# Mixing products in column tiles with a column of ones beside v, and row rounding on GpSimd, in an eight-stage network of one core

**Trace summary.** How to read it: one execution, slowest core, us unless ns; L and a number is a source line. 1 busy time by engine, 2 the same in 40 slices (tenths; PEclk the granted TensorE clock), 3 DMA queues, 4 the chain that set the end, 5 groups by cost and what they waited for, 6 DMA issues and landing times. The chain is left out here.

```text
span 4070.8 us, 70687 instructions
## 1 busy us (share of the span) xinstructions
PE 3267.7 (80%) x27254; PEld 2520.8 (62%) x27254; DVE 2768.3 (68%) x5034; ACT 1742.5 (43%) x2418; POOL 696.9 (17%) x511
## 2 busy tenths in 40 slices
PE   6999998288839988995967989866778888627996
PEld 5777776288826766765754555544546666526996
DVE  5777774268747766675666787877778898774553
ACT  2766673044405544552003333326645555402442
POOL 0000000434451001101003545440011010011010
PEclk8999996589969999996988999988989999758998
DMA  2000000365420000000001000000000000000001
GB/s 83 1 1 1 1 1 1 105 210 200 166 59 2 2 2 10 2 2 21 0 0 42 1 1 0 0 0 0 0 12 2 1 2 2 1 0 26 10 5 37
DMA packets 47433, 103.11 MB, mean 25 GB/s; under 512 B 12853, under 2 KB 32036, under 8 KB 40740
## 3 DMA queue, kind: packets, MB, share of 16 engines
q1 hardware_dynamic: 39288, 86.46, 6.4%
q0 software_dynamic: 7904, 13.29, 1.1%
HBM read 80.68 MB, written 19.01 MB: 24 GB/s over the span
## 5 line engine op out<-in xcount | busy, mean ns | idle before, releaser
L2434 POOL TENSOR_TENSOR gla_taken<-gla_state,gla_qt 128x456 f32<-128x456 f32 x256 | 278.6, 1100 | 280.2 <-DVE gla_state L2665 191.0
L2665 DVE TENSOR_TENSOR_SCAN gla_state<-gla_at,gla_ps 128x460 f32<-128x460 f32 x256 | 267.9, 1095 | 32.3 <-DVE gla_rows L2621 8.0
L2502 PE MATMUL gla_po<-gla_taken,gla_place 128*128 128x456 f32 x512 | 242.5, 557 | 0.0
L2493 PEld LDWEIGHTS gla_ps<-ident,gla_wide 115*128 115x128 f32 x1024 | 116.6, 144 | 153.1 <-issue 84.4
L535 PE MATMUL rff_pa<-rff_cosines 128*114 128x114 f32 x1024 | 200.1, 278 | 5.2 <-ACT rff_cosines L607 5.2
L2083 PE MATMUL top_py<-top_w,top_zt 128*114 x768 | 180.2, 397 | 23.1 <-DVE top_w L2099 23.1
L1362 PE MATMUL xmoe_py<-xmoe_w,xmoe_inner 128*114 128x256 f32 x1536 | 192.5, 281 | 1.2 <-DVE xmoe_inner L1390 1.2
L601 ACT ACTIVATE rff_size<-rff_less,rff_br 128x912 f32<-128x912 f32 x128 | 134.4, 1050 | 137.2 <-DVE rff_less L690 136.5
L1362 PEld LDWEIGHTS xmoe_py<-xmoe_w,xmoe_inner 128*114 128x114 f32 x1536 | 189.2, 176 | 4.9 <-issue 1.2
L535 PE MATMUL rff_pa<-rff_sines 128*114 128x114 f32 x1024 | 190.8, 269 | 0.0
L1390 DVE TENSOR_TENSOR xmoe_inner<-xmoe_inner 128x912 fp32r<-128x912 f32 x64 | 70.9, 1108 | 175.5 <-ACT xmoe_inner L1380 175.5
(11 more groups left out here) (595 smaller groups left out, 8553.9 us busy)
## 6 DMA issues: line engine op xcount, KB each, us to landing
blocks_w<-in_top_w SPq DMA_DIRECT2D x44, 1024.0 KB, 6.6
top_xd<-first_zero SPq DMA_DIRECT2D x1, 5632.0 KB, 18.4
blocks_x<-top_xd SPq DMA_DIRECT2D x22, 256.0 KB, 4.2
top_yd<-blocks_y POOLq DMA_DIRECT2D x22, 256.0 KB, 4.2
xmoe_w<-in_xmoe_w SPq DMA_DIRECT2D x16, 256.0 KB, 2.8
out<-resid SPq DMA_DIRECT2D x1, 3648.0 KB
patches<-in_patches SPq DMA_DIRECT2D x8, 444.0 KB, 6.7
blocks_b<-in_top_b SPq DMA_DIRECT2D x22, 128.0 KB, 3.5
```

What stands on the lines that cost most here:

```text
L2434: pool.tensor_tensor(taken[:, w % 4], state[:, w % 4, :, 1:], qt[:, q, w // DH], ALU.mult).then_inc(taken_ready, 1)
L2493: last = pe.transpose(ps[:, w % 4, j * L:(j + 1) * L], wide[:L, w % 4, j, :], c.ident[:L, :L])
L2502: pe.matmul(po[:, m, :N], place[:, e, :], taken[:, w % 4].rearrange("p j t -> p (j t)"), start=e == 0, stop=e == DH - 1).then_inc(o_sum, 1)
L2665: dve.tensor_tensor_scan(state[:, w % 4].rearrange("p j t -> p (j t)"), at[:, q, w // DH].rearrange("p j t -> p (j t)"), ps[:, w % 4, :G * ...
```

**Starting point.**

| what | us or share |
|---|---|
| time, median of three runs (4063.74 to 4072.82) | 4071.9 |
| profiled execution: its own time, its span | 4072.45, 4070.8 |
| granted TensorE clock, mean | 0.896 |
| TensorE busy, VectorE busy | 3267.7 (80%), 2768.3 (68%) |
| ScalarE busy, GpSimd busy | 1742.5 (43%), 696.9 (17%) |
| random features: first to last mix starts | 92.4 to 671.7 |
| differential: first to last mix starts | 2995.4 to 3524.7 |
| differential: 64 maxima, 64 copies of the mix | 131.4, 29.1 |

**Task.**

```
# random features (16 heads of 16, 128 features, so 256 waves)
qf, kf = phi(q), phi(k)                       # [cos, sin] of t @ Wr + br
Kv  = einsum('bnhf,bnhd->bhfd', kf, v)
z   = 1.0 / (einsum('bnhf,bhf->bnh', qf, kf.sum(axis=1)) + 1e-06)
out = einsum('bnhf,bhfd->bnhd', qf, Kv) * z[..., None]
y   = out @ Wp.T + bp
# softmax attentions: ternary ("tern"), grouped and causal ("gqa"), differential ("diff")
attn = softmax(q k^T * scale)                 # 16 maps a sequence; diff has 32
ctx  = attn @ v                               # diff: (map 1 - lambda * map 2) @ v, then a norm a head
y    = ctx @ Wo.T
# ternary network
xq = round(x * 127 / max|x|)                  # a row's own scale
```

**Patch.** Random features: v with its one is padded to 32 columns and becomes the loaded weight, and `pair` is moved, so that the four sequences of a head go to four column tiles; the result (channels on the partitions) is copied by ScalarE and turned by TensorE in four more steps (m0 to m3) of the shared bank. VectorE divides out of PSUM, a quarter of the heads at a time. All sixteen places for steps are taken. Softmax attentions: v has a column of ones and zeros up to 32 columns beside it, the pass with `one` is gone, each of the four mixes of a round has 114 columns of its own in the bank, and four transposes turn them back instead of three; the rows of the output weights are put in the new order on the host. Ternary network: the rounding of a group's rows moves from ScalarE to GpSimd.

```diff
+SLOTS = ("z0", "z1", "q0", "m3", "q1", "k0", "k1", "m0", "o0", "o1", "v0", "m1", "v1", "y0", "y1", "m2")
...
-        v1 = c.sb(st, "rff_v1", [P, 2, G, H, DH + 1])
+        v1 = c.sb(st, "rff_v1", [P, 2, G, H, ROWS])                       # ROWS = 32
...  # TensorE, step of the shared bank
+                    if x[0] == "m":
+                        pe.wait_ge(mix_kept, 4 * g + k + 1)
+                        for n in range(4):
+                            last = pe.transpose(px[:T, 0, n * P:(n + 1) * P], mixed[:, n * T:(n + 1) * T], c.ident[:])
...  # TensorE, mix of one head
-                    if h % 4 == 0:
-                        pe.wait_ge(mix_ready, 4 * g + h // 4 + 1)
+                    if h % 4 == 0 and 4 * g + h // 4:
+                        pe.wait_ge(mix_kept, 4 * g + h // 4)
                     for j in range(G):
-                        at = (DH + 1) * (G * (h % 4) + j)
-                        last = pe.matmul(pg[:T, 0, at:at + DH + 1], pair[:T, h % 2, j * T:(j + 1) * T],
-                                         v1[:T, parity, j, h, :], start=True, stop=True)
+                        last = pe.matmul(pg[ROWS * j:ROWS * (j + 1), 0, h % 4 * T:(h % 4 + 1) * T],
+                                         v1[:T, parity, j, h, :], pair[:T, h % 2, j * T:(j + 1) * T],
+                                         start=True, stop=True)
...  # ScalarE: after Abs of heads 6, 10, 14 and of head 2 of the next group
+                def keep_mix(g, n):
+                    act.wait_ge(mix_sum, H * g + 4 * n + 3 + 3)
+                    act.activation(mixed[:], pg[:, 0, :N], ACT.Copy).then_inc(mix_kept, 1)
...  # VectorE
+                    if x[0] == "m":
+                        turned = px[:T, 0, :].rearrange("p (h j d) -> p h j d", h=4, j=G)
+                        link.after(dve.tensor_scalar(inverse[:T], turned[:, :, :, DH], 1e-6 * RFF, None, ALU.add))
+                        link.after(dve.reciprocal(inverse[:T], inverse[:T]))
+                        dve.tensor_tensor(o[:T, parity]...[:, 4 * k:4 * k + 4], turned[:, :, :, 0:DH],
+                                          inverse[:T]...to_broadcast([T, 4, G, DH]), ALU.mult).then_inc(step_done, 1)
-                def keep_mix(g, q):
-                    dve.tensor_copy(mixed[:T, 4 * q:4 * q + 4]..., pg[:T, 0, :4 * G * (DH + 1)]).then_inc(mix_ready, 1)
-                def divide(link, g, parity):    # tensor_scalar, reciprocal, tensor_tensor over all 16 heads
...  # softmax attentions, TensorE
-                        pe.matmul(po[rows, 0, part * T:(part + 1) * T],
-                                  vz[:T, parity, j, v:v + 2, :].rearrange("p a d -> p (a d)"),
-                                  pt[:T, n % 2, 4 * x + quarter, :], start=x == 0, stop=False)
-                    for quarter in range(4):
-                        rows = slice(QUARTER * quarter, QUARTER * (quarter + 1))
-                        last = pe.matmul(po[rows, 0, 2 * T:3 * T], one[:T, QUARTER - 1 - x:2 * QUARTER - 1 - x],
-                                         pt[:T, n % 2, 4 * x + quarter, :], start=False, stop=x == 3)
+                        last = pe.matmul(po[rows, 0, x * T:(x + 1) * T],
+                                         vz[:T, parity, j, head // (H // s.kv), :],
+                                         pt[:T, n % 2, 4 * x + quarter, :], start=True, stop=True)
...
-                    for part in range(3):
-                        last = pe.transpose(po[:T, 0, part * P:(part + 1) * P], mixed[:, part * T:(part + 1) * T],
+                    for x in range(4):
+                        last = pe.transpose(po[:T, 0, x * P:(x + 1) * P], mixed[:, x * T:(x + 1) * T],
                                             c.ident[:])
...
-                    act.activation(mixed[:], po[:, 0, :3 * T], ACT.Copy).then_inc(mix_kept, 1)
+                    act.activation(mixed[:], po[:, 0, :N], ACT.Copy).then_inc(mix_kept, 1)      # N = 456
...  # ternary network: taken out of ScalarE's program, where it stood at the third sequence of a group
+            @block.gpsimd
+                def round_rows(g):
+                    pool.wait_ge(grid_ready, g + 1)
+                    for j in range(G):
+                        last = pool.tensor_scalar(zr[:T, j, :], z[:T, j, :], grid[:T, j:j + 1], ROUND,
+                                                  ALU.mult, ALU.add)
+                    last.then_inc(x_ready, 1)
```

More of the change, by code:

```diff
@@ L389, with slot_steps @@
 ROWS = 32
+SLOTS = ("z0", "z1", "q0", "m3", "q1", "k0", "k1", "m0", "o0", "o1", "v0", "m1", "v1", "y0", "y1", "m2")
+def slot_steps():
+    plan, count = {}, len(NEXT)
+    for g in range(NG):
+        for h, x in enumerate(SLOTS):
+            of = g + 1 if x in NEXT else g - 1 if x in LAST or x == "m3" else g
+            if 0 <= of < NG:
+                plan[g, h] = x, of, count
+                count += 1
+    return plan, count
+SLOT_PLAN, AFTER_SLOTS = slot_steps()
 def query_block(s):
@@ L437, in random_feature_attention @@
         pair = c.sb(st, "rff_pair", [P, 2, N])
-        mixed = c.sb(st, "rff_mixed", [P, H, G, DH + 1])
-        inverse = c.sb(st, "rff_inverse", [P, H, G])
+        mixed = c.sb(st, "rff_mixed", [P, N])
+        inverse = c.sb(st, "rff_inverse", [P, 4, G])
         o = c.sb(st, "rff_o", [P, 2, G, D])
@@ L447, in random_feature_attention @@
         (w_in, wr_in, cleared, fixed, prep_s, z_ready, step_sum, step_done, angle_sum, less_ready,
-         size_ready, waves_ready, pair_sum, pair_ready, mix_sum, mix_ready, o_ready, link_s) = c.sems(
+         size_ready, waves_ready, pair_sum, pair_ready, mix_sum, mix_kept, link_s) = c.sems(
             "w_in wr_in cleared fixed prep z_ready step_sum step_done angle_sum less_ready "
-            "size_ready waves_ready pair_sum pair_ready mix_sum mix_ready o_ready link", "rff")
+            "size_ready waves_ready pair_sum pair_ready mix_sum mix_kept link", "rff")
         def bank_of(count):
@@ L455, in bank_of, with carried @@
             return steps_bank if n == SPREAD - 1 else pp[:, n:n + 1]
[L457 to L461, removed]
+        def carried(g, h):
+            return [SLOT_PLAN[g, h]] if (g, h) in SLOT_PLAN else []
         with nc.Block() as block:
@@ L495, in step @@
                         pe.wait_ge(z_ready, g + 1)
-                    if x == "o0":
-                        pe.wait_ge(o_ready, g + 1)
-                    if x[0] in "zo":
+                    if x[0] == "m":
+                        pe.wait_ge(mix_kept, 4 * g + k + 1)
+                        for n in range(4):
+                            last = pe.transpose(px[:T, 0, n * P:(n + 1) * P], mixed[:, n * T:(n + 1) * T], c.ident[:])
+                    elif x[0] in "zo":
                         src = z if x[0] == "z" else o[:, q]
@@ L560, in group @@
                         pairs(H * g + h, h)
-                        for x, count in carried(part, h):
-                            step(x, g - 1 if x in LAST else g + 1, 1 - q, first_step(g, part) + count)
+                        for x, of, count in carried(g, h):
+                            step(x, of, of % 2, count)
                 for count, x in enumerate(NEXT):
@@ L577, in _ @@
                     mix(NG - 1, 1, h)
-                for count, x in enumerate(LAST):
-                    step(x, NG - 1, 1, BEFORE_LAST + count)
+                for count, x in enumerate(("m3",) + LAST):
+                    step(x, NG - 1, 1, AFTER_SLOTS + count)
             @block.scalar
@@ L602, in group @@
                                        scale=-1.0).then_inc(size_ready, 1)
+                        if h % 4 == 2 and h >= 6:
+                            keep_mix(g, h // 4 - 1)
+                        if h == 2 and part != "first":
+                            keep_mix(g - 1, H // 4 - 1)
                         act.wait_ge(pair_sum, r + 1)
@@ L609, in group @@
                         if h:
-                            for x, count in carried(part, h - 1):
-                                read(x, g - 1 if x in LAST else g + 1, 1 - q, first_step(g, part) + count)
+                            for x, of, count in carried(g, h - 1):
+                                read(x, of, of % 2, count)
                 for count, x in enumerate(NEXT):
@@ L619, in _ @@
                 group(NG - 1, 1, "last")
-                for count, x in enumerate(LAST):
-                    read(x, NG - 1, 1, BEFORE_LAST + count)
+                keep_mix(NG - 1, H // 4 - 1)
+                for count, x in enumerate(("m3",) + LAST):
+                    read(x, NG - 1, 1, AFTER_SLOTS + count)
             @block.vector
@@ L626, in _ @@
                 dve.memset(v1[:, :, :, :, DH:DH + 1], 1.0)
+                dve.memset(v1[:, :, :, :, DH + 1:ROWS], 0.0)
                 dve.memset(quarter[:], math.pi / 2)
@@ L639, in _ @@
                 dve.sem_inc(pair_ready, 2)
-                dve.sem_inc(mix_ready, 1)
                 def read(link, x, g, parity, count, px=steps_bank):
```

(83 more changed lines are left out.)

10 lines of the change are left out of this document (removed).

**After the run.** The edit saved 2.4% of the run time.

The kernel after the change takes 3972.84 us (median of four runs, 3960.56 to 3977.59), beside 4072.05 us before: the ratio is 0.9756, with a 95% interval of 0.9731 to 0.9782. The forecast was 3952 us. The profiled execution took 3960.56 us, the fastest of the four; its span is 3959.0 us against 4070.8, so the traces differ by 112 us where the medians differ by 99.

The account below looks back on a forecast made before the run. The prediction took TensorE to bound the random features and, mostly, ternary and grouped attention. Its terms, 58 + 36 + 22 + 4 = 120 us, gave 3952 us, with a range of 3918 to 3988.

Parts of the forecast that it names:

- 58 for the random features: Random features: 83 us saved on mixes, 16 us spent on turning steps, a few waits returning; 58 us taken.
- Random features are bound by TensorE: Random features: TensorE sets the time, busy 99.99 of 100 us at full clock, against VectorE's 73.84.
- The new mix saves 0.65 us a head, 83 us: Random features: a head's four mixes, about 0.85 us, drop to 0.20; 83 us over 128 heads.
- The price of 0.20 us: Random features: the new mix's assumed cost, from column-tiled attention passes that start 0.20 us apart.
- The turning steps cost 16 us: Random features: 32 new steps of four transposes cost about 0.5 us each, 16 us.
- A few waits come back: Random features: VectorE would fill over 80% of the shorter head and ScalarE gets 32 copies, so 58 us is taken.
- Ternary and grouped attention: 36 of 42 us: Softmax attentions, 32 rounds each: 0.65 us saved a round, TensorE 95.68% busy against VectorE's 71.33; 36 us taken.
- Differential attention: 22 of 42 us, since VectorE is busy 87.96 and TensorE waits for the exponential: Differential attention, 64 rounds: TensorE is busy only 82.52, so 22 us of 42 possible is taken.
- The ternary network: 4 us, since GpSimd starts the roundings a sequence earlier: Ternary network: ScalarE loses four roundings a group, GpSimd starts them a sequence earlier; eight groups give 4 us.
- If the reads come late, TensorE waits at each step and its clock goes: Shared bank, all sixteen places used: random features at clock 0.79 take 661 us, kernel about 4090; slower given 0.02.

**Why the prediction was right in the main and wrong in its parts.**

The main cause of the gain, 4072.1 to 3972.8 us, is TensorE work taken out of stages that TensorE's time sets: the mixes of the random features as column tiles (51 us with that part alone), then the softmax attentions without the pass for the sums (40 us alone), and with it the rounding of the ternary network off ScalarE (11 us by its stage). The three add up to 102 us, and 99 were measured.

The forecast was 120 us, put together from 58 for the random features, 36 for ternary and grouped attention, 22 for differential attention and 4 for the ternary network.

- "Random features are bound by TensorE": right. It was busy 99.99 of 100 us and still is 98.90; issuing the new mix twice lengthened the stage by 20.8 us.
- "The new mix saves 0.65 us a head, 83 us": mis-sized. TensorE is held 0.33 us a mix where it was 0.82, so 0.49 us a head, 63 us. The price of 0.20 us was the distance between passes of one kind in a row; one lone set of four tiles between full-width work takes 0.33. Issued twice in a row the mix takes 0.53, so a second set does add 0.20. That small-M products whose outputs start at partitions 32j run at once is what the Trainium skill, "TensorE: Matmul & The Clock Gate", section "Why this matters for your kernels", says; the trace agrees: the mix's eight matmul instructions of some 0.27 us each fill a block of 0.40 us, where eight of some 0.25 us filled 0.97 before. Turning the product round also made the weight loads shorter, 0.11 us each (32 columns) where they took 0.18 (114 columns), and no run parts what the tiles gave from what the shorter loads gave.
- "The turning steps cost 16 us": they take 0.53 us each, 17 us for 32.
- "A few waits come back": right in size. A group of heads fell by 4.5 us where the work fell by 5.7 (16 x 0.49 - 4 x 0.53); TensorE waits about 1.1 us a group, for the division in quarters, for the cosines and once for the copied pairs. In eight groups the sum is 36 us, and 58 were forecast.
- The stage gained 51 us, and the 15 us beyond those 36 were not in the forecast. Before the change the clock was at its lower level for 31 us near the end of this stage, an estimated 15 us lost, and after it was not. With one division left out of the old kernel that stretch went and a shorter one, 17 us, came elsewhere, with TensorE busy throughout; in another trace with the old random features unchanged a second stretch of 20 us came, and the stage took 650.2 us for 641.9. So the old mix goes with a low stretch in four traces of four and the new one in none of four, also when it is issued twice; why is not shown. That these 15 us made good much of what the forecast had too high is luck.
- "Ternary and grouped attention: 36 of 42 us": the step that failed. They gained 18. The forecast had only the busy shares of a stretch, TensorE 95.68 against VectorE 71.33, to say that most of the saving arrives. With every mix issued twice, a microsecond of mix is worth 0.57 here, which would make 24 of 42. Part of the loss is at the turn of a group, where VectorE takes the statistics before it normalizes the row that TensorE needs: TensorE's wait for it grew from 9.6 to 13.5 us in ternary attention, and dips of the clock went from three to four there and from two to six in grouped. With VectorE's order swapped in both kernels the new mix gains 14.6 and 8.6 us, 23 together for 18. In these two kernels TensorE's busy time fell by 19.9 and 14.3 us and its idle time rose by 5.3 and 5.7. Why the rest of the 42 does not arrive no run took apart. The wait for the row, before and after the change:

```profile
PE tern_px L1611 <- DVE tern_z L301: 9.6, 5, 1.9
...
PE tern_px L1625 <- DVE tern_z L301: 13.5, 5, 2.7
```

- "Differential attention: 22 of 42 us, since VectorE is busy 87.96 and TensorE waits for the exponential": it gained 29. The wait was misread: from 3000 to 3525 us TensorE waited 4.9 us for the exponential and 52.2 for VectorE's subtraction of the maximum, and a further 25.2 for the heads' norm, also VectorE's. After the change the waits for VectorE are longer, 63.1 and 31.4 us. So 17 of the 46 us by which TensorE's busy time fell turned into these two waits, and 29 arrived. Issued twice, a microsecond of mix was worth 0.58 here too. VectorE's mean share did not sort the stages: the one where it was highest paid back the most. The waits before, and the longest one after:

```profile
PE diff_ps L1648 <- DVE diff_p L1863: 52.2, 35, 3.3
...
PE diff_pp L1660 <- ACT diff_p L1784: 4.9, 6, 1.0
...
PE diff_ps L1662 <- DVE diff_p L1871: 63.1, 42, 3.5
```

- "The ternary network: 4 us, since GpSimd starts the roundings a sequence earlier": mis-sized, it was about 11, and the reason is another. ScalarE's four roundings (0.59 us each) stood in its own program once a group, ahead of the next product's input, and they began 6.4 us after VectorE's last step of the rows' scales in the second group and some 2 us after it in the groups behind (2818.13 and 2820.08); on GpSimd (0.48 us each) they begin 0.3 us after it (2719.74 and 2720.00). In most groups that is under 2 us earlier and not a sequence, which takes some 6. TensorE's waits for them, 12.4 us over seven turns, are gone but for the first of the stage; its wait for the turned rows' copy grew from 8.4 to 14.5 us. Before, the operation and the wait:

```profile
L2818 ACT ACTIVATE bit_zr<-bit_z,bit_shift,bit_grid x32: 584/587/599, 2744.1 to 2921.8; 114x256 f32<-114x256 f32 x32
```

```profile
PE bit_pi L2749 <- ACT bit_zr L2818: 29.3, 8, 16.9
```

and after:

```profile
L2870 POOL TENSOR_SCALAR bit_zr<-bit_z,bit_grid x32: 475/478/492, 2675.8 to 2839.7; 114x256 f32<-114x256 f32 x32
```

```profile
PE bit_pi L2756 <- POOL bit_zr L2870: 16.7, 1, 16.7
```

- "If the reads come late, TensorE waits at each step and its clock goes": did not come. Its waits for VectorE's reads of these steps are 4.2 us from 100 to 620 us, and the granted clock is 1.00 there.

The sum of 120 us came out near the measured one in part by luck: terms that were too high (random-feature work by 22 us, ternary and grouped attention by 18) were partly made good by three that were too low, the clock (15), differential attention (7) and the ternary network (7). So corrected the terms make 109 us. The traces differ by 112 and the medians by 99; the profiled execution after the change was 12 us under its own median, and in which stages executions differ so is not shown.

**What to carry to other kernels.**

Where a product moves few columns (17 here) past a full-size loaded weight, turn it round so that four of them fill column tiles; price a lone set by the gap to the work behind it (0.33 us here), not by the pitch of sets in a row (0.20). Do not take a stage's mean busy shares as the part of a saving that arrives: issue the suspected work twice and read what a microsecond of it is worth in each stage (0.8 in the random features, 0.57 in the attentions). After a gain, look at the turns between groups, where a short wait for another engine is followed by a dip of the clock; there a swap of two operations was worth 8.0 us in ternary attention after the change, where it was worth 4.0 to 7.5 before, though 8.8 of the 13.5 us of wait that it removed came back at the scores.

**What the runs showed of the hardware that was not expected.**

TensorE's clock was granted at 1.2 GHz, half, for 17 us in which it was busy without a break (15.00 of 15.00 us, clock 0.50), after some 490 us at 2.4 GHz, in the kernel with one division left out; the other three traces with the old mix show such a stretch of about 31 us that begins shortly after 605 us, after a single wait of 0.7 us, and one of them a second, of 20 us from 658 us, again with TensorE busy throughout. Kernels with the column-tiled mix, one of them with every mix issued twice, kept 2.4 GHz until the heads were done. A stage with the same code, at the same place in the program, moved by 4 to 8 us from trace to trace (218.4 and 214.6 us for the ternary network, 503.5 to 511.5 for the top-1 experts, 641.9 and 650.2 for the old random features), so differences of one stage below that are not to be read without a second trace.
